# The first part of an eight-core transformer layer rebuilt: loads, norms, and where the first score rows come from

**Profiler page.** The page is one execution under the profiler, slowest core; times in us unless marked ns, Lnnn a source line. Parts: engine busy times, 40 slices in busy tenths (PEclk is TensorE's granted clock), DMA queues, the critical chain, the costliest instruction groups (busy, mean ns, idle before and its releaser), DMA issues.

```text
span 159.3 us, 2969 instructions; the slowest of 8 cores (158.6 to 159.3 us)
## 1 busy us (share of the span) xinstructions
PE 145.8 (92%) x1058; PEld 79.4 (50%) x1058; DVE 112.6 (71%) x181; ACT 102.5 (64%) x197; POOL 44.7 (28%) x70
## 2 busy tenths in 40 slices
PE   5378998999899999999999999999999999979791
PEld 5265988754344434344443444444444434269681
DVE  0397674857688899999989889799899515645601
ACT  3111573355556889978978888789789788733160
POOL 8786896756003421000000000000000002302300
PEclk9999999999999999999999999999999999999999
DMA  3920000044102213122122112000000000000011
GB/s 93 265 66 0 0 0 6 14 101 101 47 21 64 50 35 89 37 71 52 33 57 68 34 38 70 2 6 0 2 2 4 2 2 0 2 4 2 0 66 66
DMA packets 4311, 6.27 MB, mean 39 GB/s; under 512 B 1096, under 2 KB 1576, under 8 KB 4296
## 3 DMA queue, kind: packets, MB, share of 16 engines
q1 hardware_dynamic: 4008, 5.56, 13.7%
q10 hardware_dynamic: 288, 0.52, 1.1%
HBM read 1.64 MB, written 0.52 MB: 14 GB/s over the span
## 4 chain that ended last, share of the span: by engine, by line
PE 79%; DVE 8%; DMA 3%; ACT 3%; issue 2%; POOL 2%; ACTq 0%
PE shared L796 22%; PE st_bank L777 17%; PE s_pair L746 10%; PE st_bank L644 5%; PE s_pair L660 5%; DMA res<-in_x 3%; DVE xn L482 3%; PE s_pair L806 3%; PE s_pair L627 2%; POOL rstd L276 2%; PE s_pair L632 2%; PE st_bank L766 2%; DVE stats L469 2%; PE shared L618 1%; PE shared L650 1%
## 5 line engine op out<-in xcount | busy, mean ns | idle before, releaser
L564 DVE TENSOR_REDUCE row_max<-s_pair 128x2 f32<-128x1024 f32 x64 | 77.3, 1226 | 10.9 <-PE s_pair L746 10.0
L427 ACT ACTIVATE probs<-st_bank 128x512 f32<-128x512 f32 x122 | 66.0, 593 | 15.1 <-PE st_bank L777 13.0
L796 PE MATMUL shared<-probs,v_aug 128*32 128x256 f32 (+1 forms) x456 | 39.4, 417 | 0.5 <-ACT m_turned L435 0.2
L777 PE MATMUL st_bank<-q_rows,k_rows 64*128 64x512 f32 x122 | 34.8, 482 | 0.0
L746 PE MATMUL s_pair<-k_rows,q_rows 64*128 64x512 f32 x128 | 31.6, 432 | 0.0
L321 POOL CAST m_stage<-row_max 128x8 fp32r<-128x8 f32 x16 | 3.0, 189 | 76.0 <-DVE row_max L564 76.0
L777 PEld LDWEIGHTS st_bank<-q_rows,k_rows 64*128 64x128 f32 x122 | 14.3, 183 | 19.0 <-ACT probs L427 11.8
L796 PEld LDWEIGHTS shared<-probs,v_aug 128*32 128x32 f32 x456 | 9.2, 107 | 18.8 <-ACT probs L427 10.1
L746 PEld LDWEIGHTS s_pair<-k_rows,q_rows 64*128 64x128 f32 x128 | 13.6, 185 | 5.6 <-issue 5.0
L644 PE MATMUL st_bank<-w_t,h 128*128 128x128 f32 x128 | 15.9, 279 | 0.2
L644 PEld LDWEIGHTS st_bank<-w_t,h 128*128 128x128 f32 x128 | 15.2, 195 | 1.5 <-ACT h L359 1.0
(11 more groups left out here) (110 smaller groups left out, 140.4 us busy)
## 6 DMA issues: line engine op xcount, KB each, us to landing
q_rows<-q_parts SPq DMA_DIRECT2D x28, 64.0 KB, 2.0
k_rows<-k_parts SPq DMA_DIRECT2D x28, 64.0 KB, 2.0
res<-in_x SPq DMA_DIRECT2D x2, 256.0 KB, 6.4
h<-in_w ACTq DMA_DIRECT2D x2, 256.0 KB, 6.7
out<-res SPq DMA_DIRECT2D x2, 256.0 KB, 2.1
const<-in_consts SPq DMA_DIRECT2D x1, 451.5 KB, 8.6
q_rows<-m_turned SPq DMA_DIRECT2D x16, 8.0 KB
probs<-in_select SPq DMA_DIRECT2D x1, 128.0 KB, 8.4
```

The costliest lines, as they stand in the source:

```text
L427: e.activation(probs[:, v % PROB_SLOTS, kt, s, :], ring_bank(n)[:, :], ACT.Exp, scale=SCALE)\
L564: e.tensor_reduce(row_max[:, v % 2, :, t], score_bank(n)[:, :, :], AX.X, ALU.max).then_inc(s_used, 1)
L777: e.matmul(ring_bank(n)[:, :], k_rows[rows, g, hh, kt * P:(kt + 1) * P], q_rows[rows, g, hh, :], start=True, stop=True).then_inc(bank_fill ...
L796: i = e.matmul(shared[VW * n:VW * n + VW, cols], v_aug[:, b, kt, GROUP * c + n, :], probs[:, slot, kt, s, cols], start=(kt == 0 and half = ...
```

**Starting point.**

| | us |
|---|---|
| time, median of 3 (161.14 to 161.43) | 161.15 |
| the profiled execution, its own time | 161.12 |
| its span, slowest core | 159.3 |
| TensorE busy | 145.8 (92%) |
| VectorE busy | 112.6 (71%) |
| ScalarE busy | 102.5 (64%) |
| GpSimd busy | 44.7 (28%) |
| q_rows and k_rows loads, each from issue to landing | 2.0 |

**Task.**

```python
x = L0_attn_x                                       # (16, 512, 128) f32, two sequences per core
x = x + 0.5 * ffn(layernorm(x), W1, b1, W2, b2)     # ternary W1, W2; exact gelu; 128 -> 512 -> 128
x = x + attn(layernorm(x), wq, bq, wk, bk, wv, bv, wo, bo)   # 16 heads of 8, softmax over 512 keys
x = x + 0.5 * ffn(layernorm(x), W1, b1, W2, b2)

def _ternary(w):
    scale = jnp.maximum(jnp.mean(jnp.abs(w)), 1e-08)
    w_t = jnp.clip(jnp.round(w / scale), -1.0, 1.0)
```

**Change tried.** The weights are loaded by SyncE's queue behind x, and the constants in two pieces, the small ones first. VectorE's forms with one tensor and scalars become forms with two tensors in the norms and thresholds. B's first norm is centred on ScalarE, A is centred before the thresholds of w1, and A is turned between the two sums of absolute values. A's feed-forward output goes to two banks, its residual and the turned A are handled in halves. The first group's rows come from projections with weights laid out in rows (`wk_rows`, `wq_rows`): ScalarE makes the high part, VectorE (and GpSimd for the second pair of q) the rest. The projections of A for the other groups, and all of B's, stand between units 0 to 8 in place of the fillers. GpSimd's clears and additions are put in another order; V is added in on GpSimd for A too.

```diff
-WARM_UP, RAMP, TAIL = (6, 4), (4, 1, 1, 1, 1, 1, 1, 2, 2, 2, 2, 2, 2, 2), 4
+WARM_UP, TAIL = (14, 2), 4
...
-            e.dma_start(const[:, :], consts).then_inc(const_in, 16)
-            e.dma_start(select_raw[0:OF_GROUP, :], select).then_inc(select_in, 16)
+            e.dma_start(w1_raw[:, :], w1).then_inc(w_in[0], 16)
+            e.dma_start(w2_raw[:, :], w2).then_inc(w_in[1], 16)
+            e.dma_start(const[:, SMALL:], consts[:, SMALL:]).then_inc(small_in, 16)
+            e.dma_start(const[:, 0:SMALL], consts[:, 0:SMALL]).then_inc(const_in, 16)
 
             e.wait_ge(set_up, 2)
             load_fill(A, slice(1, NG))
             load_rows(1, 0, 2 * TERMS)
-            load_rows(2, 0, 2 * TERMS)
             for v in range(GROUPS * PAIRS):
                 load_max(v)
-                if v < 2:
-                    load_rows(3, TERMS * v, TERMS * (v + 1))
-                elif v < 2 + PAIRS * NG:
-                    if v == 2:
-                        load_fill(B, slice(NG, GROUPS))
-                    g, part = divmod(v - 2, PAIRS)
-                    load_rows(NG + g, TERMS * part, TERMS * (part + 1))
+                for n in range(LOADS * v, LOADS * (v + 1)):
+                    g, of_group = divmod(n + 2 * 2 * TERMS, 2 * TERMS)
+                    if g < GROUPS:
+                        if g == NG and of_group == 0:
+                            load_fill(B, slice(NG, GROUPS))
+                        load_rows(g, of_group, of_group + 1)
...
-            e.dma_start(w1_raw[:, :], w1).then_inc(w_in[0], 16)
-            e.dma_start(w2_raw[:, :], w2).then_inc(w_in[1], 16)
...
             add_row(B, b2_half[:, :], first)
-            clear_rows(B, k_rows, slice(NG, GROUPS))
+            clear_rows(A, q_rows, slice(1, NG))
             inverse_std(A, att)
-            add_row(A, bo_r, att)
-            clear_rows(B, q_rows, slice(NG, NG + 2))
+            for g in range(NG, GROUPS - 1):
+                clear_rows(B, k_rows, slice(g, g + 1))
             inverse_std(B, att)
-            set_v(B)
-            add_row(B, bo_r, att)
-            clear_rows(B, q_rows, slice(NG + 2, GROUPS))
+            low_of_whole(A, 0, q_parts, att[A].q_lo)
+            clear_v(A, 1)
+            ones_of_v(A)
+            e.wait_ge(q_rows_full, 1)
+            e.tensor_tensor(q_rows[:, 0, 1, :], q_rows_whole[:, :], rows_high[:, 1, 1, :], ALU.subtract).then_inc(q_first[1], 1)
+            low_of_whole(A, 1, k_parts, att[A].k_lo)
 
...
-
             for v in range(GROUPS * PAIRS):
                 split_max(v)
-                if v == 1:
-                    low_of_whole(0, q_parts, att[B].q_lo)
+                if v == 0:
+                    clear_rows(B, k_rows, slice(GROUPS - 1, GROUPS))
+                    clear_rows(B, q_rows, slice(NG, NG + 1))
+                    low_of_whole(B, 0, q_parts, att[B].q_lo)
+                elif v == 1:
+                    add_to_v(A)
+                    low_of_whole(B, 1, k_parts, att[B].k_lo)
+                    clear_rows(B, q_rows, slice(NG + 1, NG + 2))
                 elif v == 2:
-                    low_of_whole(1, k_parts, att[B].k_lo)
+                    clear_rows(B, q_rows, slice(NG + 2, GROUPS))
                 elif v == 3:
...
+                    clear_v(B, 0)
+                    clear_v(B, 1)
+                    ones_of_v(B)
+                elif v == 4:
+                    add_to_v(B)
+                elif v == 5:
+                    add_row(A, bo_r, att)
+                elif v == 6:
+                    add_row(B, bo_r, att)
...
+            def high_rows(which, hh, cols, ps, count, bank, is_low, bias, signal):
+                e.wait_ge(ps, count)
+                e.activation(rows_high[:, which, hh, cols], bank[:, cols], ACT.Identity, bias=bias[:, hh:hh + 1],
+                             scale=is_low).then_inc(signal, 1)
+            def parts_high(b, ps, parts, bias, signal, bank):
+                e.wait_ge(ps, 1)
+                e.activation(parts[:, b, 0, :], bank[:, :], ACT.Identity, bias=bias).then_inc(signal, 1)
+            def whole_out(b, n, bank):
+                bias = (bq_c, bk_c, None)[n]
+                if bias is None:
+                    e.wait_ge(att[b].v_ps, 1)
+                    e.activation(whole[b][:, n, :], bank[:, :], ACT.Copy).then_inc(whole_done[b], 1)
+                else:
+                    e.activation(whole[b][:, n, :], bank[:, :], ACT.Identity, bias=bias).then_inc(whole_done[b], 1)
 
...
             high(A, first, shared)
+            e.wait_ge(small_in, 16)
+            centred_by_scale(B, first, centre_ready[0])
+            gelu(A, first, range(2))
+            high(B, first, st_bank[1])
+            gelu(A, first, range(2, FT))
+            gelu(B, first)
+            x_turned(A, st_bank[0:2], 2)
             e.wait_ge(const_in, 16)
-            gelu(A, first)
-            high(B, first, st_bank[1])
-            e.wait_ge(select_in, 16)
-            e.activation(select_r[0:OF_GROUP, :, :, :, :].rearrange("p t a h m -> p (t a h m)"), select_raw[0:OF_GROUP, :],
-                         ACT.Copy).then_inc(select_ready, 1)
-            gelu(B, first)
-            x_turned(A, shared)
-            qk_high(A, st_bank[1], st_bank[0])
-            for hh in range(PAIRS):
-                e.wait_ge(q_picked, hh + 1)
-                e.activation(q_rows[:, 0, hh, :], st_bank[1][:, :], ACT.Copy).then_inc(q_first, 1)
-                if hh == 0:
-                    centred_by_scale(B, att)
-            e.wait_ge(k_picked, PAIRS)
-            e.activation(k_rows[:, 0, PAIRS - 1, :], st_bank[0][:, :], ACT.Identity, bias=k_fill).then_inc(k_first, 1)
...
-            x_turned(B, shared)
-            for n in range(3):
-                whole_out(n)
+            high_rows(1, 0, EARLY, q_rows_ps, 1, st_bank[2], is_low_q, bq_low, q_rows_high)
+            for n in range(2):
+                high_rows(0, 0, HALF[n], k_rows_ps, n + 1, s_pair[1][:, n, :], is_low_k, bk_low, k_rows_high)
+            high_rows(1, 0, LATE, q_rows_ps, 2, st_bank[0], is_low_q, bq_low, q_rows_high)
+            parts_high(A, att[A].q_ps, q_parts, bq_c, att[A].q_hi, st_bank[1])
+            whole_out(A, 0, st_bank[1])
+            high_rows(0, 1, ALL, k_rows_ps, 3, st_bank[2], is_low_k, bk_low, k_rows_high)
+            high_rows(1, 1, ALL, q_rows_ps, 3, st_bank[0], is_low_q, bq_low, q_rows_high)
+            e.activation(q_rows_whole[:, :], st_bank[0][:, :], ACT.Identity, bias=bq_rows[:, 1:2]).then_inc(q_rows_full, 1)
+            parts_high(A, att[A].k_ps, k_parts, bk_c, att[A].k_hi, shared)
+            whole_out(A, 1, shared)
+            centred_by_scale(B, att, centre_ready[1])
+            whole_out(A, 2, st_bank[1])
+            x_turned(B, [shared])
+            table_of(ACT.Exp)
+            parts_high(B, att[B].q_ps, q_parts, bq_c, att[B].q_hi, st_bank[2])
+            whole_out(B, 0, st_bank[2])
...
-                        table_of(ACT.Exp)
+                        parts_high(B, att[B].k_ps, k_parts, bk_c, att[B].k_hi, st_bank[1])
+                        whole_out(B, 1, st_bank[1])
+                        whole_out(B, 2, shared)
...
+                e.tensor_tensor(var_eps[:, b, :], mean_var[:, b, :, 1], eps[:, :], ALU.add).then_inc(n.step, 1)
...
-                    i = e.tensor_scalar(xn[:, b, j, :], res[:, b, j, :], mean_var[:, b, j, 0:1], rstd[:, b, j:j + 1],
-                                        ALU.subtract, ALU.mult)
-                i.then_inc(n.step, 1)
+                    e.scalar_tensor_tensor(xn[:, b, j, :], res[:, b, j, :], mean_var[:, b, j, 0:1],
+                                           rstd[:, b, j:j + 1].broadcast_to([P, D]), ALU.subtract, ALU.mult).then_inc(n.step, 1)
...
+            def ffn_residual(b, ffn, bank, pieces=1):
                 e.wait_ge(ffn[b].biased, 1)
                 r = rowed(res[:, b, :, :])
-                e.scalar_tensor_tensor(r, bank[:, :], 0.5, r, ALU.mult, ALU.add).then_inc(ffn[b].done, 1)
...
+                for n in range(pieces):
+                    cols = slice(n * L // pieces, (n + 1) * L // pieces)
+                    e.wait_ge(ffn[b].o_ps, (n + 1) * T // pieces)
+                    e.scalar_tensor_tensor(r[:, cols], bank[n][:, 0:L // pieces], 0.5, r[:, cols], ALU.mult, ALU.add)\
+                        .then_inc(ffn[b].done, T // pieces)
+            def rows_out(which, hh, cols, high, count, bank, bias, rows, signal):
+                e.wait_ge(high, count)
+                e.scalar_tensor_tensor(rows[:, 0, hh, cols], bank[:, cols], bias[:, hh:hh + 1], rows_high[:, which, hh, cols],
+                                       ALU.add, ALU.subtract).then_inc(signal, 1)
+            def centre_of(b, norm, ready):
+                e.wait_ge(norm[b].step, CENTRED)
+                e.scalar_tensor_tensor(centre[:, :], mean_var[:, b, :, 0], -1.0, rstd[:, b, :], ALU.mult, ALU.mult)\
+                    .then_inc(ready, 1)
...
+            e.wait_ge(set_up, 2)
```

(185 more changed lines are left out.)

185 lines of the change are left out of this document (79 added, 106 removed).

**Outcome.** Faster: a run takes 6.8% less time than it did.

The changed kernel takes 150.15 us (median of 4, 150.08 to 150.44) against 161.14 us (median of 4) beside it on the same chip: ratio 0.932, 95% interval 0.930 to 0.934, 11.0 us less. The profiled execution's span on the slowest core fell from 159.3 to 148.4 us. The range of the prediction, 151.8 to 158.2 us, did not hold the time.

What follows compares the result with a forecast made beforehand. One dependent chain, not an engine, was taken to bound the kernel where the change acts. Terms 4 + 4.5 - 2 = 6.5 us earlier took 161.15 to 154.7 us, range 151.8 to 158.2.

Steps and rivals of the forecast that it cites:

- The frame: Where the change acts: one dependent chain, not an engine, bounds the kernel; the end moves with the steady stretch's start.
- The start up to A's residual: Up to A's residual at 21.60 us: centring A moves into the wait for w1's sum; residual 4 us earlier.
- near 11: Start of A's hidden matmuls, at 13.27 us before: they should start near 11 us.
- From residual to first scores: 21.60 to 34.58 us: shorter var_eps, no splitting, select matmuls or their fillers, halves overlap; 12.98 becomes about 8.5, 4.5 saved.
- The fill: Units 0 to 9 take 15 us instead of 12.8, about 1 us returns from units 9 to 13; net loss 2.
- The way to the other side: Fill without fillers falls to TensorE's slow pace and waits: 22 us instead of 13, time 162 us; slower, chance 0.05.

**Why the prediction was wrong.**

The main cause of the 11.0 us is a shorter chain of dependent work before the steady pace: the first scores start at 25.16 instead of 34.51 us, 9.35 of the 10.9 us by which the span shrank. The other 1.84 us come from the fill between the first scores and the first weighted sum, 19.61 instead of 21.45 us, and from there to the end nothing was gained. No single edit carries the 9.35 us. Shown by undoing one alone in the changed kernel: the weights on a queue of their own again put the first scores 4.59 us later (154.5 us), six warm-up matmuls instead of fourteen 3.49 us later (153.6 us), one-tensor forms in the norms 3.66 us later (153.8 us). Together that is more than 9.35 us, and they overlap: in all three TensorE, left idle or short of work, falls to its slow level on the slowest core and runs part of the chain at half its pace. Where cores kept the fast level, the weights on a queue of their own cost 1.7 to 1.9 us; the one-tensor forms cost some 2.2 us without the clock. What an edit costs when it is undone is not its share of the gain, and the order of the statements, the work in halves and the new way to the first rows were not undone.

**The frame was right.** The prediction said that the kernel is bound here by one chain, and that the end moves with the start of the steady pace. It does. From the first weighted sum to the end it was 103.3 us before and 103.6 us after.

**The start up to A's residual: mechanism right, size too small.** It was put at 4 us earlier and measured 5.6. The order of the work went as forecast: A is centred from 6.47 to 7.62 while w1's sum is awaited, and the hidden matmuls start at 10.20 instead of 13.27. What the term left out is TensorE's pace. The eight hidden matmuls took 3.76 us before, with the granted clock of core 0 at 0.50 (1.2 GHz) from 12 to 14 us, and 2.10 us after, with 1.00: 1.66 us. Of the rest, the earlier start of the hidden matmuls gave 3.07 us, where the prediction had some 2.3 ("near 11"), and A's output behind them 0.87, where some 1.7 were left for it. What the engine had done before differed: it was idle for 2.51 us up to 7.34 and had short gaps behind that; in the changed kernel the longer warm-up runs until 8.20. With the short warm-up alone put back, the eight took 3.75 us again and the kernel 153.6 us. "TensorE: Matmul & The Clock Gate", Part 1, of the Trainium skill says that the engine's clock has an idle level of 1.2 GHz and a busy one of 2.4 GHz, set by how busy it has been of late; core 0 agrees, at 0.50 and 1.00.

**Loads on one queue.** The prediction had no term for when x lands. It landed at 3.54 instead of 6.31 us, because the weights stand behind it in the same queue. With the weights alone moved to the second queue again, x of A landed at 6.29 us and x of B at 7.95, and the kernel took 154.5 us. "DMA: Bandwidth & Descriptors", Issuing engines are not separate DMA queues, of the Trainium skill says that transfers started by different engines run on the same 16 DMA engines and interleave; x of A, later by 2.75 us beside the weights, agrees.

**From residual to first scores: mechanism right, a little too large.** 4.5 us were forecast and 3.75 came (12.91 to 9.16 us). The selecting matmuls and the splitting ahead of them are gone, as the two traces show; that part was not undone by itself. Two waits were overlooked: GpSimd's clear of `q_rows` runs until 18.88 us and holds `rstd`, for which `var_eps` is ready at 18.23, and B's residual and statistics (22.47 to 24.07 us) stand on VectorE ahead of A's first rows. The two-tensor forms were priced at only the 0.6 us of `var_eps`. They were worth far more in the new order, since A's centring now runs beside GpSimd's clears: in the one-tensor form its first piece took 2.74 us, until those ended, TensorE stood idle for 1.96 us and then ran at 0.53 from 24 to 26 us, and the kernel took 153.8 us. "SBUF — State Buffer", SBUF: two separate sides, of the Trainium skill says that a VectorE operation in a two-port mode and a GpSimd operation exclude each other for a whole instruction. That run's trace agrees in kind, and shows one VectorE instruction held through three GpSimd clears (19.95 to 22.68 us).

**The fill: wrong sign, and the step that failed worst.** A loss of 2 us was forecast: units that took 12.8 us would take 15, because A's later projections and all of B's come in and ScalarE has some 11 us of evictions there, and about 1 us would come back behind them. Instead 1.84 us were gained. That is 3.8 us off, against 4.55 us by which the time was missed. (The 12.8 us, given to units 0 to 9, run from the scores of unit 0 to those of unit 8.) The 11 us were right, since ScalarE is busy for 10.84 us there; the step that failed is the overlap. ScalarE's work runs beside TensorE's 11.82 us, and the projections took the place that fillers and selecting matmuls had held: TensorE was busy for 11.75 us before. In the changed kernel a unit is 1.06 us of projection and 0.43 us of scores back to back on TensorE, and from unit 0 to unit 8 it takes 12.25 us where it took 12.78 with fillers. The chain went through ScalarE once, for 3.9 us, and TensorE was idle for 0.31 us of them. One more matmul of 0.23 us before each of units 1 to 8 lengthened this stretch by 1.18 us, which idle time of TensorE would have swallowed. Behind unit 8, up to the first weighted sum, 1.3 us were gained, about what the prediction had: 8.67 against 7.36 us. With the fillers of units 9 to 13 put back in the changed kernel it was 9.53 us, and the kernel took 152.4 us. So the fillers were worth 2.17 us there, and 0.86 us of that was lost to the new order.

**The way to the other side was a real one.** It said that a fill without fillers could fall to the slow pace. In the kernel before, with the 24 in front of units 0 to 13 taken out, it did: core 3 had a granted clock of 0.50 from 36 to 62 us, and the kernel took 164.9 us instead of 161.5. In the changed kernel projections stand in the fillers' places, and every core shows 1.00 from 25 to 45 us.

**What to carry to other kernels.**

When an engine with two clock levels sits on a dependent chain, price each matmul of the chain by what the engine does just before it: an edit that fills or opens a gap moves the pace of everything behind it. Useful matmuls in the place of fillers kept the level here and made nothing longer; fillers taken away with nothing in their place cost more than they had. A wait on another engine can cost twice, once for itself and once for the level that TensorE loses during it. Look at all cores for that: some fall and some do not, and the slowest sets the time. In a fill, add up each engine's work per unit and take the largest, and do not lay one engine's sum end to end.

**What the runs showed of the hardware.**

- The slow level can last under full load: after its fall, core 3 of the kernel before with 24 fillers taken out was busy for 10.00 of 10.00 us from 50 to 60 us and still at 0.50.
- A VectorE centring in the one-tensor form (128x128, f32) took 2.74 us beside three GpSimd clears of 0.9 us each, until 0.1 us after the last had ended. In the kernel before, one took 1.81 us beside a single clear of 1.80 us. The four pieces in the two-tensor form took 1.14 us together beside the same three clears. Beside GpSimd's `rstd` (128x4) the four in the one-tensor form took 1.11 us.
- The same four loads of 256 KB landed x of A at 3.54 us when all were issued in a row on one queue, and at 6.29 us when only the two weight loads were moved to a second queue. ScalarE's first sum, which waits for w1, started at 6.41 us then, instead of 7.28.
- TensorE's fall can strike only some of the eight cores of one execution, which do the same work: with the weights on the second queue the eight hidden matmuls took 2.14 us on cores 0 and 4, and 3.78 us on core 3.
